# Repeated products on TensorE ahead of four stages of the edge layer

**Trace summary.** How to read it: one execution, slowest core, us unless ns; L and a number is a source line. 1 busy time by engine, 2 the same in 40 slices (tenths; PEclk the granted TensorE clock), 3 DMA queues, 4 the chain that set the end, 5 groups by cost and what they waited for, 6 DMA issues and landing times.

```text
span 715.5 us, 9184 instructions
## 1 busy us (share of the span) xinstructions
PE 578.1 (81%) x2942; PEld 488.5 (68%) x2942; DVE 485.9 (68%) x1283; ACT 332.6 (46%) x785; POOL 222.5 (31%) x212
## 2 busy tenths in 40 slices
PE   3497914999999998997886589999999998794653
PEld 2376701688888798976865457898788996684532
DVE  6876896635644686268998789618447673688765
ACT  2645152465255384243764345772634752374131
POOL 4222250470035311232274434341532025203302
PEclk9698965899999999998999899999999999897876
DMA  7300020000000000310220212200000003001122
GB/s 224 91 1 1 1 89 0 0 2 0 1 1 1 1 1 2 117 60 0 60 60 28 91 60 60 60 1 0 1 1 1 1 1 118 1 1 59 59 60 59
DMA packets 28502, 24.60 MB, mean 34 GB/s; under 512 B 3739, under 2 KB 22683, under 8 KB 28453
## 3 DMA queue, kind: packets, MB, share of 16 engines
q1 hardware_dynamic: 27012, 19.25, 9.0%
q0 software_dynamic: 1440, 4.72, 2.2%
HBM read 15.58 MB, written 8.39 MB: 33 GB/s over the span
## 4 chain that ended last, share of the span: by engine, by line
PE 57%; DVE 29%; ACT 5%; POOL 4%; issue 3%; DMA 1%; DVEq 0%; ACTq 0%; POOLq 0%
PE bank L1341 29%; PE bank L1621 12%; DVE stats L1153 5%; PE bank L1538 5%; PE bank L1537 4%; POOL ZL L583 2%; ACT ZH L656 2%; PE bank L1525 2%; PE bank L1513 2%; DVE XF L1248 1%; DVE ZL L1125 1%; DVE SV L1061 1%; DVE XF L1322 1%; PE bank L1594 1%; POOL small L606 1%
## 5 line engine op out<-in xcount | busy, mean ns | idle before, releaser
L606 POOL TENSOR_TENSOR small<-small,minus_half 128x8 f32<-128x8 f32 x32 | 55.1, 1722 | 281.3 <-DVE small L1146 281.3
L583 POOL TENSOR_TENSOR ZL<-XF,ZH 128x512 fp32r<-128x512 f32 x64 | 85.2, 1362 | 131.8 <-ACT ZH L656 131.8
L656 ACT ACTIVATE ZH<-bank 128x128 fp32r<-128x128 f32 (+1 forms) x112 | 35.6, 322 | 112.4 <-PE bank L1341 112.1
L868 ACT ACTIVATE XF<-XF,small 128x128 f32<-128x128 f32 x128 | 51.8, 486 | 63.6 <-POOL small L608 50.1
L1125 DVE TENSOR_TENSOR ZL<-bank,ZH 128x128 fp32r<-128x128 f32 (+1 forms) x112 | 37.6, 346 | 63.2 <-ACT XF L656 48.2
L1341 PE MATMUL bank<-QH,YR 128*128 128x384 f32 x256 | 75.7, 336 | 0.0
L1538 PE MATMUL bank<-ZL,BTH 128*128 128x512 f32 x192 | 70.1, 396 | 0.0
L1537 PE MATMUL bank<-ZH,BTH 128*128 128x512 f32 x144 | 57.5, 400 | 2.8 <-POOL ZL L583 2.2
L1153 DVE BATCH_NORM_STATS2 stats<-XF 128x6 f32<-128x128 f32 x256 | 55.9, 281 | 2.2
L1621 PE MATMUL bank<-ZH,RH 128*128 128x512 f32 x128 | 51.6, 403 | 3.2 <-POOL ZL L583 2.7
L1621 PE MATMUL bank<-ZL,RH 128*128 128x512 f32 x128 | 51.3, 401 | 0.0
(11 more groups left out here) (283 smaller groups left out, 1528.8 us busy)
## 6 DMA issues: line engine op xcount, KB each, us to landing
XF<-in_x SPq DMA_DIRECT2D x16, 256.0 KB, 4.9
XT<-in_xT SPq DMA_DIRECT2D x16, 256.0 KB, 3.7
x_rows<-XF SPq DMA_DIRECT2D x16, 256.0 KB, 2.3
out_x<-XF SPq DMA_DIRECT2D x16, 256.0 KB, 2.8
XF<-in_adj SPq DMA_DIRECT2D x1, 1024.0 KB, 5.4
Q<-in_L_gnn_W SPq DMA_DIRECT2D x1, 448.0 KB
Z<-x_rows,ends_at POOLq DMA_INDIRECT x16, 3.6
Q<-in_L_gnn_w_neigh SPq DMA_DIRECT2D x2, 64.0 KB, 4.6
```

What stands on the lines that cost most here:

```text
L583: g.tensor_tensor(lo, whole, raw(hi), ALU.subtract).then_inc(pool_done[s], 1)
L606: g.tensor_tensor(sm[:, 6, :], sm[:, 5, :], minus_half[:, :], ALU.pow).then_inc(pool_done[s], 1)
L656: return A.activation(out_, in_, ACT.Copy, **more)
L868: A.activation(to[s][:, a, b, :], src[s][:, a, b, :], ACT.Identity, bias=sm[:, 0, at_c:at_c + 1], scale=sm[:, 6, at_c:at_c + 1]).then_inc( ...
```

**Old kernel.**

| | us |
|---|---|
| median of 3 runs | 720.18 |
| lowest and highest | 717.96, 720.71 |
| the profiled execution | 717.28 |
| its span, first to last instruction | 715.5 |

**Reference program.**

```python
Xq = (H @ W_lin.T).reshape(bt, n, h, dh)
Xv = (H @ W_val.T).reshape(bt, n, h, dh)
Qs = Xq[:, src]
Kt = Xq[:, dst]
e = jnp.einsum('behd,hd->beh', jax.nn.leaky_relu(Qs + Kt, LRELU_SLOPE), a)
e = e + jnp.log(A0[src, dst] + EPS)[None, :, None]
...
attn = ex / denom[src]
...
Y = jax.ops.segment_sum(attn[..., None] * Vt, src, num_segments=n)
return Y @ W_out.T
```

**Modification.**

`keep_awake` is called at the start of `gather`, `spread` and `wout`. For four of the stages it issues a number of matmuls with the same operands, a 128 x 128 block of BTH against its 512 columns, each of which starts a new sum and overwrites `bank[free][0]`. Nobody reads that result. Ahead of the first there is one wait: for ScalarE to have read the last product of `l2` of stream 1, or for VectorE to have read the last bank of `scatter` of stream 0.

```diff
+            awake = {("wout", 1, 0): (1, 30), ("gather", 1, 1): (1, 22), ("spread", 1, 1): (0, 20),
+                     ("gather", 0, 1): (1, 26)}
+
+            def keep_awake(turn, s, stage):
+
+                free, n = awake.get((stage, turn, s), (0, 0))
+                if n == 0:
+                    return
+                if free == 1:
+                    pt.wait_ge(act_done[1], after(act_steps, turn, "l2", 2 * NB * GB - 1))
+                else:
+                    pt.wait_ge(dve_done[0], after(dve_steps, turn, "y3", NB - 1))
+                for _ in range(n):
+                    T.matmul(bank[free][0][:, :], BTH[:, 0, 0:P], BTH[:, 0, :], start=True, stop=True)
...
             def gather(turn, s):
+                keep_awake(turn, s, "gather")
...
             def spread(turn, s):
+                keep_awake(turn, s, "spread")
...
             def wout(turn, s):
+                keep_awake(turn, s, "wout")
```

**Outcome.** New time over old: 0.9904, so faster.

| | us |
|---|---|
| after, median of 4 runs | 712.48 (711.20 to 712.98) |
| before, median of the 4 runs beside them | 719.49 (717.96 to 720.71) |
| ratio after / before | 0.9904, 95% interval 0.9883 to 0.9926 |
| forecast | 713.2, range 709.8 to 716.9 |
| the profiled execution, its span | 712.62, 710.8 |

The forecast was 7.0 too; how far that is more than luck is said in the part on why the prediction was right. The profile shows how much of the 7.0 came where. The places are named as in the prediction: A is 1.gather, B 2.wout, C 3.gather, D 3.spread.

What follows compares the result with a forecast made beforehand. The prediction took a chain led by TensorE (57%) and VectorE (29%) as the bound, with stages behind TensorE's waits at half clock. Gains 0.2 + 1.5 + 1.9 + 3.4 = 7.0 us from 720.18 gave 713.2, range 709.8 to 716.9.

Steps and rivals of the forecast that it cites:

- A: 1.gather, 26 products in a 7.74 us wait: ScalarE's normalization covers the faster gather; gain 0.2 us, between 0 and 1.2.
- B: 2.wout, 30 products in an 8.63 us wait: wout start to scatter 3.14 us for 4.63; gain 1.5, ends 1.2 and 2.4.
- C: 3.gather, 22 products in a 6.62 us wait: gather to score 6.27 us for 8.17; gain 1.9, ends 1.0 and 2.5.
- D: 3.spread, 20 products: 4.6 us if the clock stays up; fall in spread or wout 6 in 10, so 3.4 (1.8 to 4.6).
- The bound: Whole kernel: the chain that ended last is TensorE 57%, VectorE 29%; a shorter TensorE stage helps only on that chain.
- The products are free: All four waits: 98 products at 0.233 us, 22.9 us of TensorE, end inside the waits and add nothing to the chain.
- The rest that is left doesn't lose the clock: Behind the added products: the clock stays up over the 1.3 to 1.7 us left idle, taken to hold for A to C.
- From the profile to the median: Whole kernel: the 7.0 us gain, taken from the profiled 717.28 to 710.3, is applied to the median 720.18, giving 713.2.
- Rival 1: The clock stays up throughout, in D too, and A and B gain more: about 9 us, 711; chance 0.12.
- Rival 2: The rest left loses the clock: D gives about nothing, or B or C is lost; 716.8, 715 to 719; chance 0.16.
- rival 3: Repeated products of unchanged operands aren't taken as activity; stages begin as slowly as before: 720; chance 0.06.
- Rival 4: At half clock products take 0.43 us and outlast the waits, so the kernel is slower: 722 to 731; chance 0.05.

Runs made afterwards that it cites:

- too_many: The changed kernel with products beyond the waits, 42 ahead of 2.wout, 33 ahead of 3.gather, 31 ahead of 3.spread: 713.16 us, ratio to before 0.9911.
- shallow: The changed kernel with all added products contracting 16 rows instead of 128, same columns and count: 722.49 us, ratio to before 1.0051.
- deep_again: Second execution of the kernel deep_spread, for another profile: 709.75 us (one execution), no ratio.
- a_only: The changed kernel with only the 26 products ahead of 1.gather left: 719.54 us, ratio to before 1.0006.
- after_again: The changed kernel run once more, unaltered: 711.95 us, ratio to before 0.9895.
- transposes: The changed kernel with two float32 128 x 128 transposes in place of each of the 98 products: 713.43 us, ratio to before 0.9921.
- six_places: The changed kernel with 24 products instead of 20 ahead of 3.spread, plus 9 ahead of 3.giant2 and 17 ahead of 2.qv: 709.38 us, ratio to before 0.9858.
- deep_third: Third execution of the kernel deep_spread, for the clock alone: 712.91 us (one execution), no ratio.
- d_only: The changed kernel with only the 20 products ahead of 3.spread left: 716.26 us, ratio to before 0.9961.
- deep_spread: The changed kernel with the last group's spread contracting 128 rows instead of 16, so its result differs: 710.72 us, ratio to before 0.9873.

**Why the prediction was right.**

- **The bound.** Right. The chain's shares are nearly those of before (PE 58% for 57%, DVE 29% in both), and what was won was won in stages that the chain runs through.
- **The products are free.** Right: 6.07 / 26 = 0.233, 0.236, 0.234 and 0.24 us apiece against 0.233, all inside the waits. The remaining idle times, 1.3 to 1.9 us, were forecast as 1.3 to 1.7. too_many and shallow show the price where the cover is gone.
- **The rest that is left doesn't lose the clock.** Right in B and C, in each of the ten profiles that have the full-depth products or the transposes there. The evidence for it was thinner than it looked, though: the wait of 2.42 us that had kept the clock was one execution. In deep_again the same wait was 2.42 us too, and the products behind it ran at 0.50 (354.4 to 357.6); in after it was 2.18, and they ran at 0.50 from 355.5 to 358.8. Behind the wait of 2.67 us the clock fell 0.2 us into the products in before (602.8) and 1.2 us into them in after (604.7). In A, where the prediction had the clock at 1.00 through to 1.wout's end, it failed in four of ten: in after the clock fell at 406.7, behind 1.89 us idle and during the gather; in a_only and after_again it did not. In transposes, six_places and deep_third it fell a little later, at 411.6 to 412.2, in or just behind the wait of 2.5 us that a fast gather leaves ahead of qv: what was saved had become a new wait, and the prediction had no term for it; its price was 1.2 to 1.5 us.
- **A.** 0.2 forecast, none measured, by the cover that was named. That a slow qv costs about a microsecond was right too (1.2 taken, 1.6 in d_only), but the products don't keep it from happening. The upper end of 1.2 is excluded by a_only's interval (at most 0.6).
- **B and C.** 1.5 and 1.9 forecast, 1.48 and 1.85 measured. Taking the warm stage of another group as the price was good to 0.05 us.
- **D.** The mechanism was right, shallow products as rest, as shallow and deep_spread show. The chance was probably mis-sized: I gave the fall 6 in 10, and it came in four profiles of four, which at 6 in 10 happens about once in eight. If it comes nearly always, D's value is 4.6 less the loss, not 3.4. It gave 2.6 in after; in after_again the spread began at 686.35, the scatter at 693.01 and the normalization at 702.17, 15.8 us for 18.8, which is 3.0. The loss, 1.6 to 2.0 of the 4.6 or 1.8 to 2.2 of the 4.8 measured, was near the 2.0 taken.
- **From the profile to the median.** The terms as measured give 5.9 (after) to 6.3 (after_again), the medians 7.0 and 7.5. That the profiled execution of before was a cheap one of its kind is supported by a_only, whose tail has the same program and was 0.5 us longer, and by the runs of before beside the other kernels, whose medians were 719.08 to 720.51 for a profiled 717.28. It isn't shown where all of those 2 to 3 us lie. Part is ahead of the tail: 2.spread began anywhere from 647.0 to 650.8 us in kernels that differ ahead of it in A alone, and a slow qv in A, which the profile of before didn't have and d_only's had, is 1.6 of it. As the terms that were measured add up to about 1 us less than the medians show, it is in part luck that the forecast met 7.0 to the tenth: D and A were put too high by about 1.0 in after, and the profile was cheap by about as much.
- **The rivals.** Rival 1 (the clock stays up in D) came in none of the four profiles; deep_spread, too_many and six_places make it true by other means. Rival 2 and rival 3 fell. Rival 4 fell for this change and came true in shallow.

**What to carry to other kernels.**

Where TensorE's waits are long enough to lose the clock and the stage behind lies on the chain, products that nobody reads can buy that stage back at full speed; price it by the same stage elsewhere in the trace at a clock of 1.00, and first look whether another engine covers it, as at A, and whether what is saved becomes a wait of its own ahead of the next stage. The filling must be of full depth and must end before the wait does, even if it should run at half clock for a while, for each us beyond it is a us lost. A stage of shallow products behind a rest goes on with the rest: fill ahead of it or put a full-depth stage next to it.

**What the runs showed of the hardware.**

- Products whose contraction is 16 rows deep don't hold the clock, though they occupy TensorE just as long: it fell 2.4 us into a gapless row of them behind a spread of the same depth, and 4.8 us into another (shallow). It stayed up through a spread of 128 rows (three profiles) where it fell behind one of 16 (four).
- Float32 transposes held it as products do, over 39 us in the one profile of transposes. In before the clock rose 3.0 us into a gather that ran nothing else.
- How early the clock comes back or falls differs between executions of the same code, and so does the time: 2.spread began at 647.0 to 650.8 us in kernels that differ ahead of it in A alone. A wait of 2.42 us ahead of the product at 354 kept the clock in before and lost it in deep_again. Single profiles of this kernel can be compared to 0.2 us only from a common stage onward, as the three tails of the deep spread show (60.3, 60.2, 60.3).
